# Turning the softmax maxima after a step's scores instead of between its two max products

**Profile.** One profiled execution on the slowest core, in us unless ns is written; L12 is line 12 of the kernel. 1 busy time (PEld: TensorE's weight loads), 2 busy tenths in 40 slices (PEclk: granted clock), 3 DMA queues, 4 the chain that ended last, 5 costly groups with the idle time before them and its releaser, 6 DMA issues. The chain is left out here.

```text
span 1067.7 us, 15608 instructions
## 1 busy us (share of the span) xinstructions
PE 1024.8 (96%) x5729; PEld 548.0 (51%) x5729; DVE 678.3 (64%) x923; ACT 604.6 (57%) x1120; POOL 204.1 (19%) x212
## 2 busy tenths in 40 slices
PE   5889999999999999999999999998899999999997
PEld 2443444433544434444533353333565888888874
DVE  3989786896677798578788678521487322233326
ACT  2137777777677777577788667774326222322221
POOL 5017500007200003600000030020002234333310
PEclk9989999999999999999999999999999999999999
DMA  6450230430203313203033020110680011111107
GB/s 168 114 140 27 59 63 1 123 63 1 62 2 62 82 43 62 43 21 62 1 62 62 1 62 1 60 60 1 204 289 25 26 50 56 51 54 50 51 25 241
DMA packets 38282, 70.15 MB, mean 66 GB/s; under 512 B 6849, under 2 KB 23361, under 8 KB 38209
## 3 DMA queue, kind: packets, MB, share of 16 engines
q1 hardware_dynamic: 30832, 56.42, 20.4%
q0 software_dynamic: 3744, 10.23, 3.1%
q10 hardware_dynamic: 3632, 2.51, 0.9%
HBM read 33.70 MB, written 9.31 MB: 40 GB/s over the span
## 5 line engine op out<-in xcount | busy, mean ns | idle before, releaser
L679 ACT ACTIVATE probs<-ring_ps 128x512 f32<-128x512 f32 (+1 forms) x832 | 443.1, 597 | 138.2 <-PE ring_ps L839 133.3
L952 DVE TENSOR_REDUCE mpart<-s_ps 128x2 f32<-128x1024 f32 x384 | 458.0, 1221 | 85.8 <-PE s_ps L826 85.8
L839 PE MATMUL ring_ps<-qst,kst 64*128 64x512 f32 (+1 forms) x832 | 233.3, 465 | 3.9 <-ACT probs L679 3.3
L854 PE MATMUL pv_ps<-probs,vp 128*32 128x512 f32 (+2 forms) x1664 | 222.3, 607 | 0.7 <-ACT probs L679 0.7
L839 PEld LDWEIGHTS ring_ps<-qst,kst 64*128 64x128 f32 (+1 forms) x832 | 100.8, 181 | 218.3 <-ACT probs L679 111.1
L826 PE MATMUL s_ps<-kst,qst 63*128 63x512 f32 (+1 forms) x1024 | 182.4, 400 | 8.4 <-DVE mpart L952 7.0
L826 PEld LDWEIGHTS s_ps<-kst,qst 63*128 63x128 f32 x1024 | 92.2, 186 | 69.5 <-DVE mpart L952 43.6
L1163 ACT ACTIVATE h_sb<-gu_ps 128x512 f32<-128x512 f32 x55 | 32.8, 597 | 150.7 <-PE gu_ps L1288 150.7
L1458 DVE TENSOR_TENSOR h_sb<-h_sb,gu_ps 128x512 f32<-128x512 f32 x55 | 37.8, 687 | 119.3 <-ACT h_sb L1163 119.2
L289 POOL TENSOR_SCALAR veps<-mv 128x4 f32<-128x4 f32 x8 | 1.9, 231 | 535.9 <-DVE mv L921 285.7
L1308 PE MATMUL y_ps<-wd,hT 128*128 x312 | 73.8, 379 | 0.0
(11 more groups left out here) (196 smaller groups left out, 1135.9 us busy)
## 6 DMA issues: line engine op xcount, KB each, us to landing
kst<-parts SPq DMA_DIRECT2D x45, 401.0 KB, 5.5
qst<-parts SPq DMA_DIRECT2D x48, 128.0 KB, 4.5
wgu<-in_WgT SPq DMA_DIRECT2D x16, 256.0 KB, 7.9
wgu<-in_WuT SPq DMA_DIRECT2D x16, 256.0 KB, 7.9
wd<-in_WdT SPq DMA_DIRECT2D x8, 512.0 KB, 9.7
wgu<-picked SPq DMA_DIRECT2D x8, 512.0 KB, 7.3
cold<-in_ctxT SPq DMA_DIRECT2D x3, 800.5 KB, 4.1
cold<-in_ctxT SPq DMA_DIRECT2D x6, 400.2 KB, 6.0
```

The source lines that it names most:

```text
L679: nc.scalar.activation(probs[0:w, m % NPB, h, :], ring_ps[0:w, bank(("st", idx)), :], ACT.Exp, scale=SCALE).then_inc(exp_done, 1)
L839: nc.tensor.matmul(ring_ps[0:w, bank(("st", idx)), :], kst[u % NKB][rows, h // 2, mt * P:mt * P + w], qst[u % NKB][rows, h // 2, :], start ...
L854: last = nc.tensor.matmul(pv_ps[32 * h:32 * h + c1 - c0, :], values[:, c0:c1], probs[0:w, m % NPB, h, :], start=(mt == 0), stop=(mt == MT ...
L952: nc.vector.tensor_reduce(mpart[:, :, p, t, q], s_ps[:, n % NSP], AX.X, ALU.max).then_inc(s_free, 1)
```

**Starting point.**

| what | value |
|---|---|
| time, median of 3 runs | 1067.67 us (1067.33 to 1072.71) |
| the profiled execution's own time | 1069.49 us |
| its span | 1067.7 us |
| TensorE matmul (PE) busy | 1024.8 us (96%) |
| VectorE (DVE) busy | 678.3 us (64%) |
| ScalarE (ACT) busy | 604.6 us (57%) |
| mean granted TensorE clock | 0.995 of full speed |
| exponentials, line 679 | 832 of 597 ns mean |
| reductions of max products, line 952 | 384 of 1221 ns mean |
| the turn (`MX`) on TensorE, line 766 | 16 of 277 ns median |
| negation into `mneg`, line 999 | 16 of 269 ns median |

**Reference program.**

```python
x = x + tanh(g_xattn) * xattn(layernorm(x), ctx)     # cross-attention, then relu MLP
x = x + tanh(g_ffn) * experts(layernorm(x))          # shared expert + top 2 of 8

def xattn(x, y):
    q, k, v = x @ Wq + bq, y @ Wk + bk, y @ Wv + bv   # per head: (N, 16), (M, 16), (M, 16)
    scores = einsum('bnhd,bmhd->bhnm', q, k) * 0.25
    attn = softmax(scores, axis=-1)                   # the row maximum is subtracted
    out = einsum('bhnm,bmhd->bnhd', attn, v)
    return relu(out @ W1 + b1) @ W2 + b2
```

**Change tried.** Within a step, the job `MX` is issued behind the second max product and behind the third and fourth score tile, right ahead of the weighted values (`pv`); it was issued between the two max products. Its place in the order of the bank ring moves with it, and VectorE takes it behind the second reduction of the step. Other jobs keep their place. The instructions are the same ones, in the same number.

```diff
     for u, mt, _, jobs in steps:
         m = MT * u + mt
-        ring += [("st", idx) for idx in (4 * m - 1, 4 * m) if idx >= 0] + jobs + [("st", 4 * m + 1), ("st", 4 * m + 2)]
+        mids, tops = [job for job in jobs if job[0] != "MX"], [job for job in jobs if job[0] == "MX"]
+        ring += [("st", idx) for idx in (4 * m - 1, 4 * m) if idx >= 0] + mids
+        ring += [("st", 4 * m + 1), ("st", 4 * m + 2)] + tops
...
                 for pair in chunk[0:1]:
                     score(pair)
                 for job in jobs:
-                    do(job)
+                    if job[0] != "MX":
+                        do(job)
                 for pair in chunk[1:2]:
                     score(pair)
                 st(at + 1)
                 st(at + 2)
+                for job in jobs:
+                    if job[0] == "MX":
+                        do(job)
                 if at > 0:
                     pv(MT * u + mt - 1)
...
                 for pair in chunk[0:1]:
                     top_of(pair)
                 for job in jobs:
-                    do(job)
+                    if job[0] != "MX":
+                        do(job)
                 for pair in chunk[1:2]:
                     top_of(pair)
+                for job in jobs:
+                    if job[0] == "MX":
+                        do(job)
```

**Outcome.** Change in run time: -0.4%.

| | before | after |
|---|---|---|
| time, median of 22 runs each | 1071.53 us (1067.33 to 1080.36) | 1068.62 us (1063.69 to 1070.45) |
| profiled execution: time, span | 1069.49, 1067.7 us | 1067.44, 1065.7 us |
| granted TensorE clock in it | 0.995 | 0.990 |
| PE, DVE, ACT busy in it | 1024.8, 678.3, 604.6 us | 1023.3, 678.2, 602.9 us |

The ratio of the times is 0.996, 95% interval 0.9945 to 0.9975: about 4.3 us less (2.7 to 5.9). It is a small gain, within half a per cent at its middle. Over its 22 runs the kernel before has a median of 1071.53 us, where the three runs of the page before have 1067.67 us. A time forecast from 1067.67 us is therefore compared through the ratio: 0.996 x 1067.67 = 1063.4 us.

The account below looks back on a forecast made before the run. The prediction took a TensorE-ScalarE loop to set the attention step. Moving the turn saves 0.15 to 0.25 us in 15 steps, 2.3 to 3.8 us, with 0.9 us back: 1065.1 us, range 1063.0 to 1067.8.

Parts of the forecast that it names:

- The loop that sets an ordinary step: Attention stage: first score, its exponential, fourth score and weighted values between TensorE and ScalarE set the step, 2.59 us.
- The gain of one turn: Turn's step in attention: the fourth score starts about 0.5 us sooner, saving 0.15 to 0.25 us in each of 15 steps.
- VectorE's late reading: VectorE takes turned maxima behind both reductions; the next bank user in nine units may wait 0.1 us, 0.9 us back.
- The other side: Late reading blocks the bank for a further 1.2 us reduction in nine units: about 1075 us; slower by over 0.5%, 0.06.
- The slack before the next unit: After VectorE's later taking of the turned maxima, the row still has several us before the next unit.

**Why the prediction was right in direction and mechanism, and a little short.**

The forecast was 2.6 us less (1065.1 from 1067.67), as the likeliest case within half a per cent. Measured was a ratio of 0.996 (0.9945 to 0.9975), about 4.3 us less. The forecast ratio of 0.9976 lies just outside that interval: the gain was sized too small. The forecast's own terms, a gain of 2.3 to 3.8 us with 0.9 us taken back, add up to 1.4 to 2.9 us. The 2.6 us lie near the upper end of that; this choice, and not the terms, brought the number as close as it is.

**The main cause.** The turn (the job `MX`, a small transpose on TensorE) shares three banks in a fixed order with the score tiles. Its old place, ahead of the third and fourth score tile, made the fourth wait for the step's second exponential instead of its first, which put its load 0.49 us later. Behind the fourth tile the turn leaves that tile its usual wait, and only the turn itself waits for the second exponential, overlapped with the fourth tile. From one start of the weighted values to the next the step fell from 3.08 to 3.10 us to 2.86 to 2.88 us in each of 15 units, 3.3 us in all. With the instructions moved and an empty place left at the turn's old spot in the order of the banks, the step took 3.29 to 3.31 us: the gain was gone, and the turn's own 0.21 us came on top. With the order of the banks alone moved it took 3.52 to 3.55 us in 14 units (3.31 us in the last): the turn then held everything behind it for the second exponential. So neither half gains anything alone: the place in the order of the banks decides which exponential is waited for, and the place among TensorE's instructions decides who stands behind that wait.

**The loop that sets an ordinary step** (first score tile, its exponential, fourth score tile, weighted values) was read rightly: 2.59 to 2.61 us before and after. Of the steps in which both traces have the same clock, only the turn's changed by more than 0.05 us.

**The gain of one turn**, put at 0.15 to 0.25 us, measured 0.22. The fourth tile moved ahead by 0.49 us, from 1.14 to 0.65 us behind the start of the first exponential, as forecast. The turn then took back 0.27 us of it.

**What was mis-sized: VectorE's late reading.** The forecast took off 0.1 us in nine units, 0.9 us in all, for the job in the next step that waits for the turned maxima to be read. The step that failed is the time of that reading: the forecast left the second reduction where it stood before, which puts the reading some 1.65 us behind the start of the weighted values. But the max products are no longer parted by the turn, the two reductions run in one piece of 2.36 us, and the reading came 1.27 us behind that start. The trace does name it as what ended a wait of the job's weight load, but that wait is 0.36 us long with it, and was 0.36 us long without it before. The nine steps took 3.43 to 4.25 us both times. With VectorE's order put back, so that it reads the turned maxima between its two reductions again, they stayed the same within 0.02 us. The term was zero: 15 x 0.22 = 3.3 us should have been the sum.

**The rest of the measured time.** The trace's 3.3 us lie inside the measured 2.7 to 5.9 us, and executions at equal granted clock differ by 2.4 to 3.7 us. Nothing else is needed to explain the time.

**The other side**, that the late reading blocks the bank for a whole reduction in nine units and the time is some 1075 us, didn't come: the job behind the reading began as far behind the weighted values with the late reading as with the early one (1.65 and 1.67 us). A time above that of before came only with parts of the change, 1080.3 us with the order of the banks alone and 1078.66 us with the empty place.

**The slack before the next unit**, put at several us, was enough. The DMA that brings the negated maxima is issued 1.57 us behind the start of the weighted values instead of 0.21 us. At the least it is now issued 4.6 us ahead of the next unit's first score tile, where that was 5.9 us, and no first step of a unit got longer by more than 0.05 us.

**Why not more?** The step still takes 0.27 us over an ordinary one. The turn takes the bank that the second exponential reads, and waits 0.30 us for it. The attention holds four banks of max products, three of this ring and one of weighted values, each of 512 fp32 columns. The Trainium skill, "PSUM — Partial Sum Buffer", section "Specifications (TRN2)", gives eight banks of 512 fp32 values in a partition. By that the kernel fills all of them and none was left for a fourth in the ring; no run here shows that there is no other.

**What to carry to other kernels.**

A small job in a ring of shared buffers costs more than its own time: it takes a place, and those behind it wait for a user one place later. Here that was the step's second exponential instead of its first, 0.49 us, for a job of 0.28 us. Put such a job where the user that it pushes back has the most time left, and move its place in the ring together with the instruction; the parts alone made this kernel slower (1080.3 and 1078.66 us, against 1071.16 us for the kernel before beside them).

A busy share of 96% didn't show this. The bracket at the fourth tile's weight load did, beside the distance between two like instructions in a step with the job and in one without.

A wait that names a releaser is worth a look at its length in the kernel before: if it was as long with another releaser, the new one is likely to cost nothing. Here that held for the 0.36 us ahead of the job, which stayed when the reading came sooner again.

**What the runs showed that was not expected.**

The granted clock of one and the same program on one core differed from execution to execution, 0.986 to 0.996 over 22 executions after, with spans of 1061.9 to 1068.7 us. That is twice what the change brings. It came as short stretches at lower clock, at different places: 0.60 in 4 us of the profiled execution after, where that of before had 1.00, and 0.66 in the 10 us from 70 us on in before, where after had 0.83. What starts such a stretch, no run here settles.
